# Own waits of VectorE moved one piece on, a fused last body and packed expert weights in an eight-image hybrid network

### Which function is being tuned?

```python
x = x + deformable_conv(group_norm(x))            # 9 taps, 4 gathered corners each
corr = einsum('bmc,bnc->bmn', gn, gn) / c         # gn = group_norm(x), m = n = 1024 tokens
x = x + sort(corr, axis=-1)[..., ::-1][..., round(linspace(1, 1023, 128))]
t = t + windowed_attention(ln(t))                 # windows 4, 16, 32
t = t + moe1(ln(t))                               # 8 experts, top 2, gelu, 128 hidden
t = t + ssm(ln(t))                                # 8 heads, state 32
t = t + moe2(ln(t))                               # 8 experts, top 2:
#   h = silu(flat @ w1.T) * (flat @ w3.T), hidden size 341;  y = h @ w2.T
```

### What was edited?

1. `Chain` gets `put` (the step of the semaphore alone), so that a piece can end with `put` and the next piece of that kind can begin with `wait`. The sort, the routing, the statistics and parts of F and C are written so.
2. The sort's merge alternates between two buffers and copies fewer edge cells; `rank_groups` does the last three stages in 2, 4 and 7 instructions, where `rank_pieces` gave 7 each.
3. The last body also does what the drain did, with new orders for all bodies.
4. The weights of a second-mixture expert lie packed in memory and come by one transfer, where there were five; those of the first mixture come by one, where there were two, and are fetched by ScalarE's queue.
5. In the last unit M has four PSUM banks, where it had two, and the weights of all eight experts go to the sort's buffers once the sort is over.

```diff
-def rank_pieces():
...
+def rank_groups(k):
+    groups = []
     for c, r in enumerate(RANKS):
-        if pieces and r == pieces[-1][2] + 8 * pieces[-1][1]:
-            pieces[-1][1] += 1
+        if groups and groups[-1][2] == r % 8 // k:
+            groups[-1][1] += 1
         else:
-            pieces.append([c, 1, r])
-    return pieces
+            groups.append([c, 1, r % 8 // k])
+    return groups
...
-            def inc(self, ins):
+            def put(self, ins):
                 ins.then_inc(sem[self.name], 1)
                 self.n += 1
...
                 while k >= 1:
-                    x, y = (b[:, :, k:m - k].rearrange("p r (c s k) -> p r c s k", s=2, k=k) for b in (here, there))
-                    V.tensor_tensor(y[:, :, :, 0], x[:, :, :, 0], x[:, :, :, 1], ALU.max)
-                    yield
-                    V.tensor_tensor(y[:, :, :, 1], x[:, :, :, 0], x[:, :, :, 1], ALU.min)
-                    x, y = (b.rearrange("p r (c k) -> p r c k", k=k)[:, :, ::m // k - 1] for b in (here, there))
-                    link(V.tensor_copy(y, x))
-                    yield
-                    now = 1 - now
-                    here, there = there, here
-                    k //= 2
+                    lo, hi = pairs(here, k)
+                    out_lo, out_hi = pairs(there, k)
+                    link.wait()
+                    V.tensor_tensor(out_lo, lo, hi, ALU.max)
+                    yield
...
+                    if k == 1:
+                        V.tensor_copy(edges(there, 0, 1), edges(here, 0, 1))
+                    elif k < m // 4:
+                        V.tensor_copy(edges(there, 1, k // 2), edges(here, 1, k // 2))
+                    link.put(V.tensor_tensor(out_hi, lo, hi, ALU.min))
+                    yield
...
+                    link.wait()
...
+                        lo, hi = pairs(there, k // 2)
+                        out_lo, out_hi = pairs(here, k // 2)
+                        V.tensor_tensor(out_lo, lo, hi, ALU.max)
+                        yield
+                        link.put(V.tensor_tensor(out_hi, lo, hi, ALU.min))
+                        yield
+                    k //= 4
...
             while k >= 16:
-                yield from compare(k, runs(bufs[now], k), runs(bufs[1 - now], k))
+                link.wait()
+                ins = yield from compare(k, runs(bufs[now], k), runs(bufs[1 - now], k))
+                link.put(ins)
+                yield
...
+        def fetch_e1(act, e):
+            act.dma_start(e1w[:, e % E1_SLOTS].rearrange("p a c -> p (a c)"), A["moe1_w_t"][e]).then_inc(
+                sem["e1_in%d" % (e % E1_SLOTS)], 16)
...
+        def last_unit(i, h):
+            return isinstance(i, int) and i == IMGS - 1 and h == 1
+
+        def experts_w(i, h, e):
+            if not last_unit(i, h):
+                return e2w[:, e % 2]
+            size = 2 * HID + 3 * C
+            home = (srt_a, srt_b, corr)[e // 3][:].rearrange("p g n -> p (g n)")
+            return home[:, e % 3 * size:(e % 3 + 1) * size]
+
+        def wide_banks(i, h):
+            return (FB[0], FB[1], MB[0], MB[1]) if last_unit(i, h) else (MB[0], MB[1])
...
-                sp.wait_ge(sem["y2_ps"], unit("y2_ps", i, h, max(0, 3 * (e - 1))))
+                if last_unit(i, h):
+                    sp.wait_ge(sem["ranked"], unit("ranked", i, h))
+                else:
+                    sp.wait_ge(sem["y2_ps"], unit("y2_ps", i, h, max(0, 3 * (e - 1))))
...
+                sp.dma_start(experts_w(i, h, e), A["moe2_w_t"][e]).then_inc(arrived, 16)
...
-            body(IMGS, False, False, True)
...
+            if second and not first:
+                return both(make(eng, i - 1, 1), make(eng, i, 0), make(eng, i, 1))
...
+            return both(make(eng, i - 1, 0), make(eng, i - 1, 1), make(eng, i, 0), make(eng, i, 1))
```

More of the change, by code:

```diff
@@ new lines @@
+        "SSSSSSSSSCSSCSSSSSSSSSSSCSSCSSCSSCSSCSSCCSSCSSSCSSCSSSSCSSCSSCSSSSCCSSSSCCSSSSCSSCSSCSSSS"
+    ),
+    SP_full=(
+        "MMFFMMMMMMMMMMMMMMFMM"
+    ),
+    ACT_full=(
+        "CFMCMMFCCFCFMCCCFFFFFFFCCCFCFCFMCFMMCMMMCMMCFMMMMCMMMMMMCFCMCCMCCMMCCMCCMCCMMCCFCCMCMCMMMCMCCCMM"
+        "CFFCCFFCCFFCCCMCMCCMCMMFMMFFFCCMMMFFMMMMMFFCCMFFFFCCCMMFCCCMMMFFCCMMFMFFFMCMCCCMMFFMMFFFMMFFFFFM"
+        "FFMFFFMFFFFFFFFFFFFFFFFMFFFFMMFFMMFFMMMFFCMMFFMCCMMFCMMCCCMFFMMCCMCMFFMMMMFCFMFCFFFCMFFCMMFCFMCF"
+        "FFFMCMMMFFMFFFMMFFMMMMFCMFCMFCCCMCMCCCCMCCMCMCMCCMMFFCFFFCMMFCMMMFCCMCMFMCFCCCCCCCMCMCCMMMCMFFMC"
+        "CFFFFFFFFCCCCCCCCCCCCC"
@@ new lines @@
+    PE_late=(
+        "FFMMCFCCFFCFFFCCCCCCMMMMMMCCMMMMMMMMMMMMCCMMCCMMCCCMMCCCMMCCCMMCCCMCCCMMCCCMCCMMCMMMMMMCMMCCCCCC"
+        "CCMCMMCMMMMMMMCMMMMMCMMMCMMMMCCMMMCCMMCCMMMMMMCMMMMCMCMMMMMMMMCMCCMCMMMMMMCMCCMCCCMMMMCCMMMMMMMM"
+        "MCMCMMCCMMMCCCMMCCCMCCCMCCCMMCCCMCCCMMMCCMCMMMMMMCMCCCCCCCCMCMCMMMMMMMMMMCMMMCMMMMMMMCMMMMCCMCCC"
+        "CCCCMMMMMMCMMCCMCMMMMMCMCCMCCCMMMMCCMMMMCMCMMMCCMMCCCMCCCMMCCCMMCCCMCCCMMCCCMMCCCMMMMCCCCCCCCCMC"
+        "MMCMMMCMMCMMMMCMMMCCMMCCMMMCCMMMMCMMCCMMMMMMMMMMMMMMMMMMMMMMMMMMMMMMMMMMMMMMMMMMMMMMMMMMMMMMMMMM"
+        "MMMMMMMMMMMMMMMMMMMMMMMMMMMMMMMMMMMM"
+    ),
@@ L131 @@
-    SP_drain=(
-        "CCCMMCCMCCCMMMMMMMMMMMMMMM"
-    ),
-)
-def rank_pieces():
-    pieces = []
+        "MMMMMMMMMMMMMMMMMMMMMMMMMMMMMMMMMMMM"
+    ),
+)
+def rank_groups(k):
+    assert all(r // 8 == c for c, r in enumerate(RANKS))
+    groups = []
     for c, r in enumerate(RANKS):
-        if pieces and r == pieces[-1][2] + 8 * pieces[-1][1]:
-            pieces[-1][1] += 1
-        else:
-            pieces.append([c, 1, r])
-    return pieces
+        if groups and groups[-1][2] == r % 8 // k:
+            groups[-1][1] += 1
+        else:
+            groups.append([c, 1, r % 8 // k])
+    return groups
@@ L333, in build @@
         prep = ctx.enter_context(nc.semaphore("prep"))
+        last_in = [ctx.enter_context(nc.semaphore(f"last_in{e}")) for e in range(E8)]
         n_loads = [0]
@@ L708, in dve_pre @@
             link(V.tensor_tensor(frac[:, 1], pos[:], cell[:], ALU.subtract))
-            link(V.tensor_scalar(frac[:, 0], frac[:, 1], -1.0, 1.0, ALU.mult, ALU.add))
+            link.put(V.tensor_scalar(frac[:, 0], frac[:, 1], -1.0, 1.0, ALU.mult, ALU.add))
             yield
             dve.wait_ge(sem["sig"], img("sig", i))
+            link.wait()
             for r in range(2):
@@ L714, in dve_pre @@
                                              ALU.add, ALU.mult)
-            link(ins)
+            link.put(ins)
             dve.wait_ge(sem["diag"], img("diag", i, 0))
+            link.wait()
             for r in range(2):
@@ L771, in compare @@
                 yield
-                link(V.tensor_tensor(dst[:, :, size // 2:size], lo, hi, ALU.min), name)
-                yield
+                return V.tensor_tensor(dst[:, :, size // 2:size], lo, hi, ALU.min)
             def runs(buf, m):
                 return buf[:].rearrange("p g (b m) -> p (g b) m", m=m)
-            yield from compare(2, runs(corr, 2), runs(srt_a, 2), "corr_used")
+            ins = yield from compare(2, runs(corr, 2), runs(srt_a, 2))
+            ins.then_inc(sem["corr_used"], 1)
+            yield
             now = 0
@@ L781, in dve_S @@
             while m < TOK:
-                yield from compare(m, runs(bufs[now], m), runs(bufs[1 - now], m))
+                if m == 4:
+                    dve.wait_ge(sem["corr_used"], unit("corr_used", i, h))
+                else:
+                    link.wait()
+                ins = yield from compare(m, runs(bufs[now], m), runs(bufs[1 - now], m))
+                link.put(ins)
+                yield
                 now = 1 - now
                 here, there = runs(bufs[now], m), runs(bufs[1 - now], m)
-                k = m // 4
@@ new lines, in edges, with eighth @@
+                def edges(buf, at, k):
+                    return buf.rearrange("p r (c k) -> p r c k", k=k)[:, :, at:m // k - at:m // k - 1 - 2 * at]
+                def eighth(buf, e):
+                    return buf[:, :, e * m // 8:(e + 1) * m // 8]
+                k = m // 4
+                while k >= 1:
+                    lo, hi = pairs(here, k)
+                    out_lo, out_hi = pairs(there, k)
+                    link.wait()
+                    V.tensor_tensor(out_lo, lo, hi, ALU.max)
+                    yield
+                    if m == 4:
+                        link.put(V.tensor_tensor(hi, lo, hi, ALU.min))
+                        yield
+                        link.wait()
+                        link.put(V.tensor_copy(lo, out_lo))
+                        yield
+                        break
+                    if k == 1:
[3 more added lines that the diff above has]
+                    link.put(V.tensor_tensor(out_hi, lo, hi, ALU.min))
+                    yield
+                    if k == 1:
+                        now = 1 - now
+                        break
+                    link.wait()
+                    if k == m // 4:
```

(117 more changed lines are left out.)

204 lines of the change are left out of this document (85 added, 119 removed).

### Where does the old version spend its time?

One profiled execution on the slowest core, in us unless ns is written; L12 is line 12 of the kernel. 1 busy time (PEld: TensorE's weight loads), 2 busy tenths in 40 slices (PEclk: granted clock), 3 DMA queues, 4 the chain that ended last, 5 costly groups with the idle time before them and its releaser, 6 DMA issues.

```text
span 5251.3 us, 59990 instructions
## 1 busy us (share of the span) xinstructions
PE 3963.6 (75%) x19026; PEld 2690.2 (51%) x19026; DVE 4484.3 (85%) x5651; ACT 3017.1 (57%) x7469; POOL 930.2 (18%) x580
## 2 busy tenths in 40 slices
PE   5665628887698877888688877888688877885387
PEld 4544314754366544755357543765357544553254
DVE  0297998899989998899989998999988999999621
ACT  4544326765476635875477645865467646553363
POOL 2253002600054001610045000620036000000000
PEclk8877759999898988988899988988899888886698
DMA  4232001311122011310123001310123001000001
GB/s 131 83 100 65 16 0 55 113 35 30 36 89 83 24 38 39 115 50 23 31 84 101 24 29 42 109 58 23 30 73 109 28 25 30 27 29 14 8 22 36
DMA packets 226079, 269.70 MB, mean 51 GB/s; under 512 B 26831, under 2 KB 188506, under 8 KB 225626
## 3 DMA queue, kind: packets, MB, share of 16 engines
q0 software_dynamic: 46080, 151.03, 9.6%
q1 hardware_dynamic: 179674, 114.65, 7.5%
HBM read 242.25 MB, written 23.34 MB: 51 GB/s over the span
## 4 chain that ended last, share of the span: by engine, by line
DVE 40%; PE 29%; issue 13%; ACT 6%; DMA 5%; SPq 4%; POOL 3%; DVEq 0%; ACTq 0%; POOLq 0%
PE bank L597 6%; DMA gath<-quads,idx 4%; DVE srt_b L772 4%; DVE srt_a L772 4%; PE bank L1204 3%; DVE srt_a L815 3%; POOL gath L735 3%; SPq L502 3%; DVE srt_b L815 3%; DVE srt_a L813 2%; DVE srt_b L804 2%; PE bank L607 2%; DVE srt_a L770 2%; DVE srt_b L813 2%; DVE act L1605 2%
## 5 line engine op out<-in xcount | busy, mean ns | idle before, releaser
L735 POOL DMA_INDIRECT gath<-quads,idx x576 | 930.0, 1615 | 3123.4 <-DVE idx L706 2585.7
L597 PE MATMUL bank<-diag,gath 128*128 128x128 f32 x4608 | 640.6, 303 | 222.3 <-DMA gath<-quads,idx 217.5
L597 PEld LDWEIGHTS bank<-diag,gath 128*128 128x128 f32 x4608 | 615.5, 217 | 269.6 <-DMA gath<-quads,idx 141.9
L630 ACT ACTIVATE diag<-ident,w 128x128 f32<-128x128 f32 x2304 | 696.3, 391 | 12.0 <-DVE w L719 12.0
L1517 PE MATMUL bank<-mu_t,e2w 128*128 128x512 f32 (+1 forms) x768 | 460.5, 685 | 198.6 <-DMA e2w<-moe_w_t 168.0
L1501 PEld LDWEIGHTS bank<-e2w,act 128*128 128x128 f32 (+1 forms) x3072 | 448.1, 214 | 212.3 <-issue 167.4
L1501 PE MATMUL bank<-e2w,act 128*128 128x128 f32 (+1 forms) x3072 | 450.8, 297 | 40.4 <-DVE act L1605 40.4
L1605 DVE TENSOR_TENSOR act<-act,h_s 128x512 f32<-128x512 f32 (+1 forms) x384 | 262.2, 686 | 243.0 <-ACT h_s L1575 231.1
L1521 PE MATMUL bank<-gated_u,e2w 128*128 128x512 f32 (+1 forms) x768 | 456.8, 680 | 15.3 <-ACT h_s L1575 11.7
L1569 ACT ACTIVATE act<-bank 128x512 f32<-128x512 f32 (+1 forms) x384 | 228.2, 594 | 347.8 <-PE bank L1517 345.8
L813 DVE TENSOR_TENSOR srt_a<-srt_b 128x1920 f32<-128x1920 f32 (+5 forms) x176 | 381.5, 2167 | 4.8 <-DVE arena L1421 0.3
(11 more groups left out here) (319 smaller groups left out, 7562.1 us busy)
## 6 DMA issues: line engine op xcount, KB each, us to landing
e2w<-moe_w_t SPq DMA_DIRECT2D x256, 170.5 KB
quads<-xn_tok SPq DMA_DIRECT2D x256, 64.0 KB
e1w<-L_ffn_w SPq DMA_DIRECT2D x256, 64.0 KB, 1.9
e2w<-moe_w_t SPq DMA_DIRECT2D x256, 64.0 KB
gath<-quads,idx POOLq DMA_INDIRECT x576
e2w<-moe_w_t SPq DMA_DIRECT2D x128, 42.5 KB
x_tok<-x SPq DMA_DIRECT2D x8, 512.0 KB, 4.0
out<-tm SPq DMA_DIRECT2D x16, 256.0 KB, 2.5
```

The costliest lines, as they stand in the source:

```text
L597: ins = T.matmul(FB[q % 2][:, k * P:(k + 1) * P], gath[:, g % 2, k, s * C:(s + 1) * C], diag[:, g % 2, 4 * k + s], start=(s == 0), stop=(s ...
L630: ins = SC.activation(diag[:, g % 2, n], ident[:], ACT.Copy, scale=w[:, n:n + 1])
L735: pool.indirect_dma_start(gath[:, g % 2, k], None, quads, bass.IndirectOffsetOnAxis(idx[:, TG * g + k:TG * g + k + 1], 0)).then_inc(sem["g ...
```

### How fast was the old version?

| | |
|---|---|
| median of 3 runs | 5244.01 us (5235.73 to 5248.09) |
| profiled execution: its time, and its span | 5253.13 us, 5251.3 us |
| VectorE (DVE) busy | 4484.3 us, 85% |
| TensorE (PE) busy | 3963.6 us, 75% |
| ScalarE (ACT) busy | 3017.1 us, 57% |
| DMA packets | 226079, 269.70 MB |

### What was expected?

The prediction took VectorE to bound the kernel from first sort to last, then one unit's chain. From 5244 us it took 130 us on VectorE's path and 70 us net at the end: 5044, given as 5045 us, range 4965 to 5130.

### What happened to the run time?

The kernel now needs 4.9% less time.

The changed kernel takes 4989.76 us, the median of 4 runs (4986.38 to 4994.0); the kernel before took 5246.05 us beside it. The ratio is 0.9514, with a 95% interval of 0.9496 to 0.9532: 255 us less.

A forecast was written before the change was run, and what follows sets the result against it.

The forecast's parts named there:

- new orders only as a danger: All bodies: new static orders might fit worse, doubling VectorE's 43 us idle per image, about 5340 us; chance of slower 0.04.
- VectorE bounds the stretch of the sorts: First sort to last: VectorE bounds the kernel, busy 596.56 us of an image's 640 us, TensorE 519.36.
- Half of the 880 sort waits covered, 50 us: In the 16 sorts: a wait costs some 0.11 us; covering half by another kind's piece saves 50 us.
- Edge copies and rank stages, 60 + 20 us: In the sorts' merge: halved edge copies save 60 us, rank stages with 13 instructions for 21 may save 20 us.
- The last unit's second mixture, 157 to 95 us by four banks and early weights: At the kernel's end: four banks and all weights there beforehand cut 157 us to about 95, 60 us less.
- The fused last body, 30 us less in the last unit's earlier steps for 20 us more between the sorts: Last unit's earlier steps lose the neighbour's interleaved mixture, perhaps 30 us; its VectorE work, some 20 us, joins the bound stretch.
- Packed transfers and ScalarE's issues off the path: In the steady bodies: packed weight transfers and ScalarE's issues lie off the path; no saving was counted.

### Why was the prediction right, and where its steps missed?

The forecast was 5045 us, 4965 to 5130, faster; the kernel took 4989.76 us. The direction and the range held, and the gain was 255 us where 200 was forecast. The steps came out differently.

**The main cause is one that the sum left out: the new static orders.** With the orders of before put back into the changed kernel, and its moved waits, merge, transfers and last-unit banks kept, it took 5190.61 us, ratio 0.9866 (0.9803 to 0.9928) to the kernel before, where the changed kernel has 0.9514: by this run the orders carry some 185 of the 255 us, give or take 35. The forecast named new orders only as a danger. In the trace they do two things. They let VectorE wait less: between the first and the last sort its idle time is 190.4 us, with the old orders in the changed kernel 327.1 us. And they put another kind's piece behind the writer of a wait, which is what moving a wait needs.

The 185 us are an upper figure. Idle time in the kernel before was 295.8 us, so about 31 us of the 327.1 us arise only where the old orders meet the changed pieces; the state-space step's wait for TensorE, 72.9 us in that run and 13.5 us in the changed kernel, was 9.6 us in the kernel before. A second comparison is free of this: with the new orders kept and every wait set back behind its writer, idle time is 224.1 us, 71.7 us less than in the kernel before, without a moved wait (the merge and the new transfers have a part in it too).

**That the total held is in part luck.** Without the new orders, what the forecast did count brought about 70 us (ratio 0.9866, the misfit of the old orders included) where 200 were forecast, and 5190.61 us would have been outside its range. Terms that were too high and one that was left out came near each other.

**VectorE bounds the stretch of the sorts: right.** Of the 266.8 us between the two profiled executions, 212.1 us lie there and 51.7 us in the end behind it.

**Half of the 880 sort waits covered, 50 us: right in mechanism, the count off, by the orders.** A wait behind its writer costs 0.12 us in the trace (next start after 2.32 us for 2.20 us). The new orders cover 584 sort waits, and moved waits of routing and statistics besides. With all waits back behind their writers the changed kernel took 94 us more. In the kernel before, with its own orders that cover 286, moving the sorts' waits brought only 29 us. So the waits' worth depends on the orders, and the parts do not add up: an estimate of 36 us (the 298 more sort waits covered, at 0.12 us) to 65 us (94 - 29, where the 29 us hold the sorts' waits alone) counts in the orders' 185 us as well. The Trainium skill, on the page "VectorE: DVE Perf Modes", section "The DRAIN you can't avoid", says of a chain of copies that "the semaphore costs nothing extra here". Here the measurement does not agree and decides: where the trace has a wait on the writer just in front, the next instruction starts 0.12 us later, part of it the lost overlap of two neighbouring instructions, and putting the waits back cost the 94 us.

**Edge copies and rank stages, 60 + 20 us: the sizes were too high.** The copies went from 122.3 to 73.5 us, 48.8 us less, as the largest one stays (1132 ns for 1237 ns); the rank stages from 93.4 to 84.5 us, 8.9 us less, as 13 instructions over the same cells take nearly the time of 21. And not all of it lay on the path: with the old merge and stages back VectorE was busy 44.4 us more, but the span was only 26.4 us longer, and the times 16 us, which is within their noise.

**The last unit's second mixture, 157 to 95 us by four banks and early weights: the size nearly right, half of it by another cause.** It took 101.8 us. With two banks and two slots of weights again it took 131.4 us, so these bring about 30 us: TensorE's waits for weights, 18.4 us, are gone, and it does the same matmuls in 88.48 us for 99.16 us, at a mean granted clock of 0.94 for 0.86. The other 26 us are there without them. The 157 us of before held more than the last unit's own work: 7 of the 24 VectorE products of the neighbour's mixture were still to come, now 3; with them 63 of TensorE's 489 matmuls and 16.6 us of its work left this part.

**The fused last body, 30 us less in the last unit's earlier steps for 20 us more between the sorts: wrong.** These steps took 177.4 us for 173.7 us. None of the 24 VectorE products of the neighbour's mixture came ahead of the last sort's end; 21 of them, where it was 17, now lie among these steps. With the two bodies' pieces apart again the kernel took 5006.37 us, ratio 0.9519 for 0.9514: no difference.

**Packed transfers and ScalarE's issues off the path: right for the second mixture, doubtful for the first.** With five transfers an expert in the second mixture the ratio was 0.9531 for 0.9514, within the noise. The first mixture's fetch was not undone by itself. In the kernel before, VectorE waited 49.8 us between the sorts for the first mixture's result, and TensorE 45.4 us for its weights, each six times. In the changed kernel with the old orders they were 3.1 and 4.9 us, so something else than the orders removed them, probably this fetch. These waits were on VectorE, which bounds the stretch; what their end is worth in time no run shows.

What stays open: how the orders' share behind the waits' cover, between the 72 us of idle time and the 185 - 36 = 149 us of the run with the old orders, divides over single places, and what the first mixture's fetch brings. The old orders had to be fitted to the new pieces, one more for each sort and one for each fetch, so that part of their price comes from the fitting.

### What carries over to other kernels?

In a kernel of interleaved in-order streams, the place of each piece is a cost of its own: read what the bounding engine waits for and at which piece, and ask what could have run there. A wait on an engine's own last instruction is worth moving only as far as the order puts other work in between; count these places before pricing it. Work taken from an engine that is busy 94% of the stretch that it bounds came back only in part here, as it also waits for others.

### What did the hardware show that was not expected?

- A wait that is already met is not free: the kernel with early waits and met second waits had 60528 instructions for 59078 without the second ones, and took 0.9808 for 0.9693 of the kernel before, 60 us (give or take 25) for 1450 instructions, about 0.04 us each. Between the first and the last sort VectorE's busy time is the same with and without the second waits (4348.37 and 4349.28 us); its idle time is 318.3 us for 224.1 us.
- Waits between neighbouring VectorE instructions show as busy time too: with them, the 5152 instructions of the sorts' stretch were busy 4349.28 us for 4283.81 us, as without a wait an instruction starts before the record of the one in front ends.
